# Second-layer value products issued for two key steps at a time, with four buffers of exponentials

## What was changed

The exponentials get four buffers in place of three, in both layers, and their wait for a free buffer is moved accordingly. In the second layer the value products of an even step are no longer made in the slot after that step; they are made together with those of the odd step that follows, directly before them. The number of products and the order of sums are the same, and the first layer keeps its order.

```diff
+PT = 4
-        pt = sb("pt", [P, 3, BANKS, LK])
+        pt = sb("pt", [P, PT, BANKS, LK])
...
                 if x == 0:
-                    await_(act, s_pv, s - 2)
+                    await_(act, s_pv, s - PT + 1)
...
-                act.activation(pt[:, s % 3, j, :], stb[k % TR][:], ACT.Exp, bias=bias).then_inc(s_ex, 1)
+                act.activation(pt[:, s % PT, j, :], stb[k % TR][:], ACT.Exp, bias=bias).then_inc(s_ex, 1)
...
-                                            pt[:, s % 3, j, i * LQ:(i + 1) * LQ],
+                                            pt[:, s % PT, j, i * LQ:(i + 1) * LQ],
...
                     if i == PV_AT and 0 <= t - LAG - 1 < ALL:
-                        values(t - LAG - 1)
+                        s = t - LAG - 1
+                        if s < L1_FIRST * STEPS:
+                            values(s)
+                        elif s % 2:
+                            values(s - 1)
+                            values(s)
```

More of the change, by code:

```diff
@@ L1200, in values @@
                         gs = j // 2 * UG + u
-                        ins = pe.matmul(to, vs[0][:, b, kt, gs, :], pt[:, s % 3, j, :], start=kt == 0, stop=kt == KT - 1)
+                        ins = pe.matmul(to, vs[0][:, b, kt, gs, :], pt[:, s % PT, j, :], start=kt == 0, stop=kt == KT - 1)
                     else:
```

## What the kernel has to compute

```
# layer 0
q, k, v = hidden @ Wq + bq, ctx @ Wk + bk, ctx @ Wv + bv      # 32 heads of 8; 8 key heads
attn = softmax(q . k * scale + mask);  x = layernorm(attn @ v @ Wo + bo + hidden)
# layer 1
q = layernorm(x) @ q_w + q_b;  k, v = ctx @ k_w + k_b, ctx @ v_w + v_b   # 16 heads of 16
attn = softmax(where(keymask, q . k * scale, min))
hidden = attn @ v @ cproj_w + cproj_b + x
out = hidden + gelu(layernorm(hidden) @ fc_w + fc_b) @ proj_w + proj_b
```

## The kernel as it stood

| | |
|---|---|
| median of 3 runs | 480.06 us |
| the profiled execution | 480.39 us |
| its span | 478.6 us |
| TensorE matmul busy | 434.9 us (91%) |
| VectorE busy | 316.4 us (66%) |
| ScalarE busy | 300.0 us (63%) |
| GpSimd busy | 131.9 us (28%) |
| second-layer value products | 299.1 to 441.4 us of the span |

### Profiler output for the unedited kernel

How to read it: one execution, slowest core, us unless ns; L and a number is a source line. 1 busy time by engine, 2 the same in 40 slices (tenths; PEclk the granted TensorE clock), 3 DMA queues, 4 the chain that set the end, 5 groups by cost and what they waited for, 6 DMA issues and landing times.

```text
span 478.6 us, 7482 instructions
## 1 busy us (share of the span) xinstructions
PE 434.9 (91%) x2687; PEld 201.0 (42%) x2687; DVE 316.4 (66%) x582; ACT 300.0 (63%) x587; POOL 131.9 (28%) x217
## 2 busy tenths in 40 slices
PE   5699898999988999889999999999989999899886
PEld 4334332223332233222233233545556565566675
DVE  5557776777889778977778766697769775630210
ACT  2211474787867877767776677678768656868220
POOL 6304630433337333603314531241301020010010
PEclk9877898999999999999999999999999999999999
DMA  7790347116511170342522026733221300000000
GB/s 223 240 269 7 116 115 161 37 57 125 135 59 51 34 160 9 99 120 80 145 90 86 8 64 164 238 118 104 69 68 37 105 13 13 2 12 12 0 22 23
DMA packets 35290, 41.78 MB, mean 87 GB/s; under 512 B 4016, under 2 KB 30356, under 8 KB 34164
## 3 DMA queue, kind: packets, MB, share of 16 engines
q1 hardware_dynamic: 33052, 39.95, 30.2%
q10 hardware_dynamic: 2200, 1.33, 0.9%
HBM read 25.38 MB, written 15.60 MB: 86 GB/s over the span
## 4 chain that ended last, share of the span: by engine, by line
PE 67%; DVE 10%; ACT 9%; DMA 7%; issue 5%; SPq 1%; ACTq 0%; POOLq 0%; POOL 0%; DVEq 0%
PE sc L1149 13%; PE outp L1201 9%; PE st L1169 7%; PE misc L1232 6%; PE outp L1204 5%; DVE mx L882 5%; PE misc L1307 4%; ACT pt L1011 4%; PE st L1175 4%; PE misc L1314 4%; PE misc L1225 3%; DMA stack<-qd 3%; PE misc L1254 3%; PE misc L1279 3%; PE misc L1219 3%
## 5 line engine op out<-in xcount | busy, mean ns | idle before, releaser
L882 DVE TENSOR_REDUCE mx<-sc 128x1 f32<-128x512 f32 x384 | 246.7, 685 | 94.2 <-PE sc L1149 94.0
L1011 ACT ACTIVATE pt<-st 128x512 f32<-128x512 f32 x256 | 146.3, 600 | 70.2 <-PE st L1169 69.3
L1011 ACT ACTIVATE pt<-st,kmcol 128x512 f32<-128x512 f32 x128 | 85.6, 690 | 40.6 <-PE st L1175 40.0
L1149 PE MATMUL sc<-stack 48*128 48x512 bf16 (+1 forms) x320 | 105.7, 394 | 4.2 <-DVE mx L882 3.7
L1169 PE MATMUL st<-stack 51*128 51x512 bf16 x256 | 88.5, 389 | 5.6 <-ACT pt L1011 4.3
L1201 PE MATMUL outp<-pt,vs 128*9 128x512 f32 x512 | 67.1, 596 | 0.0
L1149 PEld LDWEIGHTS sc<-stack 48*128 48x128 bf16 (+1 forms) x320 | 22.5, 95 | 78.7 <-DVE mx L882 59.1
L796 POOL CAST mparts<-mx 128x16 bf16<-128x16 f32 x24 | 5.1, 214 | 178.6 <-DVE mx L882 178.2
L1232 PE MATMUL misc<-cxT,wk 128*128 128x256 f32 x96 | 33.1, 475 | 6.3 <-DMA wk<-in_Wk 6.3
L1204 PE MATMUL outp<-pt,vs 128*17 128x256 f32 x512 | 34.5, 382 | 0.0
L1169 PEld LDWEIGHTS st<-stack 51*128 51x128 bf16 x256 | 19.8, 93 | 32.8 <-ACT pt L1011 24.0
(11 more groups left out here) (96 smaller groups left out, 476.4 us busy)
## 6 DMA issues: line engine op xcount, KB each, us to landing
kd<-parts SPq DMA_DIRECT2D x48, 128.0 KB
qd<-parts SPq DMA_DIRECT2D x45, 128.0 KB
ks<-kd SPq DMA_DIRECT2D x4, 800.0 KB
stack<-kd SPq DMA_DIRECT2D x4, 800.0 KB
stack<-qd SPq DMA_DIRECT2D x6, 384.0 KB, 6.9
cxT<-in_ctxT SPq DMA_DIRECT2D x4, 512.0 KB, 4.1
wmlp<-in_mask SPq DMA_DIRECT2D x1, 2048.0 KB, 8.6
qs<-qd SPq DMA_DIRECT2D x4, 400.0 KB
```

Of the source, the lines that this page charges most:

```text
L882: dve.tensor_reduce(mx[:, n % 2, c:c + 1], sc[k % SR][:], AX.X, ALU.max, negate=True).then_inc(s_sr, 1)
L1011: act.activation(pt[:, s % 3, j, :], stb[k % TR][:], ACT.Exp, bias=bias).then_inc(s_ex, 1)
L1149: ins = pe.matmul(sc[k % SR][:], left, right, start=True, stop=not more)
```

## Forecast, written ahead of the run

TensorE was taken to bound the second layer. Joining saves about 0.5 us in each of 16 pairs, 8 us; half the pairs keep it, 4 us, less some tenths for restarts, giving 476.5 us, range 472.0 to 480.0.

## Measured

Change in run time: +0.87%.

The changed kernel takes 484.3 us (median of 8 runs, 481.55 to 488.87) where the kernel before takes 479.98 us (8 runs, 478.37 to 481.7): a ratio of 1.0087, 95% interval 1.0056 to 1.0118. It is slower by about 4 us, and its runs scatter more. The code from the changed function on stands one line lower, so L1204 of before is L1205 here.

A forecast was written before the change was run, and what follows sets the result against it.

The forecast's parts named there:

- TensorE bounds the second layer: Second layer, 300 to 410 us: ScalarE waits 31.6 us and VectorE 24.7 us for scores, TensorE 1.1 us for maxima.
- A joined burst saves 0.5 us a pair, 8 us in all: Second-layer value products: two bursts take 2.2 us, joined 1.68 us; about 0.5 us saved a pair, 8 us over 16 pairs.
- Where dense work is missing the saving is nil, elsewhere it is kept; 4 us remain: Second-layer slots behind joined bursts: half the pairs, full of dense work, keep 0.5 us each, 4 us; elsewhere about nil.
- The fourth buffer alone does nothing: Exponentials' buffers: a fourth alone should change nothing, as no wait of the exponentials for value products shows.
- The way to the slower side: Joined bursts: ScalarE starves about 0.7 us each, TensorE waits 11 us against 8 saved, 483 us; slower by over 0.3%: 0.13.

## Afterwards

### Why the prediction was wrong

In this part a burst is the run of value products (`outp`) that TensorE makes for one key step, a joined burst that of two steps. A step has four slots; in each of them TensorE makes one tile of scores for VectorE's maxima and one of shifted scores for ScalarE's exponentials, the latter in two banks. Dense work is that of the projections and the MLP.

The main cause: during a joined burst ScalarE runs out of shifted scores, and every second step is left without a burst, so TensorE comes back to the two banks of shifted scores before ScalarE has emptied them, and waits. In the profiled executions the second layer takes 145.05 us before and 152.55 us after. TensorE's waits for ScalarE at the shifted products rise from 2.1 to 6.5 us, and its idle time in all from 10.4 to 16.1, by 5.8 us. Behind waits of about half a microsecond to a microsecond the clock fell to half three times, 10.3 us in all or 5.1 us lost. Against that stand 3.4 us saved at the bursts: the busy time of 136.4 us less those 5.1 is 131.3, and it was 134.7. The sum, 5.8 + 5.1 - 3.4, is the 7.5 us. This is an account of TensorE's time in one execution of each kernel. Over all runs the kernel lost about 4 us; in the profiled ones 3.9 us are gained before the second layer begins, with a better clock in the first 60 us (0.94 against 0.86).

- "TensorE bounds the second layer": only on average. The row behind it showed one kind of wait alone, 1.1 us for the maxima from 300 to 410 us, where TensorE was idle for 10.4 us in the whole layer. It was held back now and then by ScalarE and VectorE, and a burst is work that does not wait for a new bank of scores. That TensorE waited for ScalarE at the shifted products for only 2.1 us was itself owed to a burst in every step.
- "A joined burst saves 0.5 us a pair, 8 us in all": mis-sized. The pauses at its ends are there, 0.21 us before its first weight load and 0.42 us after its last, and one set of them is saved. The 1.10 us that a single burst adds were right as well, though 358.05 us is not the issue of the last shifted product before it: its record starts at 357.94, and 0.11 us later is where the next product follows when there is no burst. But the weight loads of a single burst, 0.58 us for 16, run ahead of the products and do not show their pace: the last load ends before the last four products start. A second burst costs 0.87 us, so a pair saves 2.20 - 1.97 = 0.23 us, 3.7 us over 16 pairs, and the busy time shows 3.4 us. The Trainium skill, TensorEngine Tiling (Array Packing), Key Properties, says that a change of tiling mode drains TensorE. The 0.42 us without a load behind each burst, where products of 17 columns give way to products of 128, agree with it.
- "Where dense work is missing the saving is nil, elsewhere it is kept; 4 us remain": this step failed. It let the waits eat the saving and no more. They grew by 5.8 us, more than the 3.4 us saved. After a joined burst ScalarE had run dry (1.59 us in one case), and then TensorE came to a step without a burst and waited: from slot to slot, the two slots behind the emptied one took 1.10 and 1.40 us where they had taken 0.91 and 1.29.
- The clock was not in the prediction. It read 1.00 for all of the second layer before, and the prediction took it as given. With four extra products ahead of the transposed maxima in five units of the changed kernel it held at 1.00 throughout, and the burst that had taken 3.43 us took 1.95. The Trainium skill, TensorE: Matmul & The Clock Gate, Part 1, has the clock follow how busy TensorE has been; the trace agrees, in that all three falls came behind waits, and where two of the waits were filled the falls behind them were gone. But not every wait is followed by a fall. Ahead of the third, the two waits of 0.70 and 0.67 us came in both of these kernels, and only one lost its clock; and a kernel with four buffers and single bursts had one fall behind a wait of 1.69 us that the kernel before went through at full clock.
- "The fourth buffer alone does nothing": held. With four buffers and single bursts the kernel took 479.44 us, 1.0012 of before (0.9986 to 1.0038).
- The way to the slower side, that ScalarE starves at the joined burst and TensorE waits for it later, 483 us, named the direction and the mechanism and got too small a chance. That its time comes near the measured 484.3 us is in part luck: it set 11 us of waiting against 8 us saved, where 5.8 us of waiting and 5.1 us of clock stood against 3.4 us. With exponentials cut from 689 to 477 ns, joined bursts still had 3.7 us more idle time than single ones (12.1 against 8.4), so the length of the exponentials is not all of it.

What is shown and what isn't: that the buffers do not cost the time is shown by the kernel with four buffers and single bursts, 479.44 us. That later products alone do not is shown, for a delay of two slots, by a kernel with four buffers in which the even step's burst comes two slots later but stays a burst of its own: 479.14 us, 0.9972 of before (0.9946 to 0.9997). The changed kernel delays it by four slots, and that delay without the joining was not tried. That the waits remain without the falls is shown by the kernel with the extra products: at full clock it still had 14.9 us of idle time in the second layer, 4.5 us more than before. It took 5.5 us longer there than before, but with 4.4 us of added products, and over all runs 483.42 us; so how much of the loss would go with the falls alone stays open, and the 5.1 us are worked out and not measured by taking them away. How the added idle time divides between ScalarE run dry and the emptied slot stays open too: two dense pieces in that slot brought it from 16.1 to 12.8 us and the wait at the shifted products from 6.5 to 3.9 us, shorter exponentials took 2 us off the surplus, and neither removed it.

### What to carry to other kernels

Work that waits for nothing new is worth most where it stands between the work that waits. A burst moved by two slots cost nothing here; two bursts made into one cost more waiting than they saved. Before gathering such work into fewer, longer bursts, ask what the engine will do in the slot that lost it, and how long the others can live on what is buffered. Price a longer burst by the pace of its products, not by the length of a short burst's weight loads, which run ahead. And an engine that seems never to wait may owe that to the very work you mean to move.

### What was unexpected of the hardware

The second layer was profiled in eight kernels. The four with single bursts lost their full clock once between them, the four with joined bursts seven times (three, three, one and none). Each time the half clock set in behind waits of TensorE of about 0.5 to 1.7 us, and stretched the work that followed them; but waits of the same lengths, and in part the very same waits, were also gone through at full clock. The fp32 value products of 17 columns started four at a time, every 0.216 us, so the 16 records more of a joined burst took 0.87 us, while the 16 weight loads of a single burst were over in 0.58 us.
